# Separate instruction orders for the stages of a two-layer gated cross-attention kernel, and five PSUM copies on another engine

## The edit

Each engine's list gets its own order for five stages: `opening` (batches 0 to 2, written out group by group, with calls of batch 1 among those of batch 0 and so on), the loop body, `last_batch`, `between_layers` (the crossing) and `last_step` (the last experts); the order in `layer1_step` is new as well. Five copies out of PSUM in the crossing, `t1q_save` 0 to 2, `t2_save` 0 and `save_pt` of the last group, move from VectorE to ScalarE. Some waits are added where the new orders need them. The instructions are otherwise the same.

```diff
+        def batches(e, opening, step, last_batch):
+            opening()
             with e.Fori(3, B - 1) as i:
-                step(i, True, True, True)
-            step(B - 1, True, True, False)
+                step(i)
+            last_batch(B - 1)
...
# ScalarE: new functions
+            def t1q_save(b):
+                e.wait_ge(t1_done, b + 1)
+                wait_ge(e, sc_done, SG * b)
+                e.activation(QT1.rearrange("p t q -> p (t q)"), m1[:, :].bitcast(F16), ACT.Copy).then_inc(t1q_saved, 1)
...
+            def t2_save(b):
+                e.wait_ge(t2_done, b + 1)
+                wait_ge(e, st_done, SG * b)
+                e.activation(QT2.rearrange("p t q -> p (t q)"), m2[:, :].bitcast(F16), ACT.Copy).then_inc(t2_saved, 1)
...
+            def save_pt(b, g):
+                e.wait_ge(pt_done, GROUPS * b + g + 1)
+                wait_ge(e, o_done, GROUPS * b + g)
+                e.activation(PT[:, :], tq_bank[:, :], ACT.Copy).then_inc(pt_saved, 1)
...
# VectorE, crossing
-                t1q_save(0)
...
-                t1q_save(1)
-                t2_save(0)
...
# TensorE, opening
+            def opening():
+                project_q(0, 0)
+                project_k(0, 0)
+                project_v(0, 0)
+                turn_q(0, 0)
+                project_q(0, 1)
+                turn_k(0, 0)
+                project_k(0, 1)
+                scores(0, 0)
+                project_v(0, 1)
+                turn_q(0, 1)
+                project_q(0, 2)
+                turn_k(0, 1)
...
+                prep(1)
+                turn_p(0, 1)
+                values(0, 0)
+                project_v(1, 0)
+                project_q(1, 0)
+                sum_weights(1, 0)
+                turn_q(0, 3)
+                turn_k(0, 3)
...
# TensorE, loop body, first half
                 project_q(i, 0)
                 project_k(i, 0)
-                if prv:
-                    scores(i - 1, 3)
                 project_v(i, 0)
-                if prv:
-                    values(i - 1, 2)
-                    out_project(i - 1, 1)
+                scores(i - 1, 3)
+                values(i - 1, 2)
+                up(i - 2, 1)
+                gate(i - 2, 1)
                 turn_q(i, 0)
...
                 turn_k(i, 0)
...
                 project_q(i, 1)
                 project_k(i, 1)
+                turn_p(i - 1, 3)
+                turn_hidden(i - 2, 0)
+                out_project(i - 1, 1)
                 project_v(i, 1)
                 scores(i, 0)
...
+                values(i - 1, 3)
+                project_q(i, 2)
                 turn_q(i, 1)
                 turn_k(i, 1)
                 project_k(i, 2)
...
# TensorE, last experts
+            def last_step(i):
+                expert_gate(i - 1, 0)
+                expert_gate(i - 1, 1)
+                expert_up(i - 1, 0)
+                expert_gate(i - 1, 2)
+                expert_up(i - 1, 1)
+                hidden_turn(i - 1, 0)
+                expert_gate(i - 1, 3)
...
```

More of the change, by code:

```diff
@@ L309, in last, with steps @@
             return min(t, SLOTS - 1) if isinstance(t, int) else t
[L311 to L317 removed]
+        def batches(e, opening, step, last_batch):
+            opening()
             with e.Fori(3, B - 1) as i:
[L319 to L327 removed]
+                step(i)
+            last_batch(B - 1)
+        def steps(e, step, last_step):
+            for i in range(1, B):
+                step(i, i + 1 < B, i + 2 < B, i + 3 < B)
+            last_step(B)
         def load_kv(e, c):
@@ L548, in layer0_step, with last_batch, between_layers, layer1_step @@
                 normalise(i, 2)
[L549 to L565, removed]
+            def last_batch(i):
+                rms_q(i, 0)
+                rms_k(i, 0)
+                normalise(i - 1, 3)
+                rms_q(i, 1)
+                rms_k(i, 1)
+                ln_c(0)
+                normalise(i, 0)
+                rms_q(i, 2)
+                rms_k(i, 2)
+                ln_f(i - 1)
+                normalise(i, 1)
+                rms_q(i, 3)
+                rms_k(i, 3)
+                normalise(i, 2)
+            batches(e, opening, layer0_step, last_batch)
+            def between_layers(i):
+                ready_layer1()
+                add_bias(0)
+                ln_c(1)
+                normalise(i - 1, 3)
+                ln_f(i - 1)
+                ln_c(2)
+                ln_c(3)
+                ln_d(0)
+                add_bias(1)
+                add_bias(2)
+                add_bias(3)
+            between_layers(B)
+            def layer1_step(i, nxt, frt, far):
                 weights(i - 1)
@@ new lines, in save_pt, with opening @@
+            def save_pt(b, g):
+                e.wait_ge(pt_done, GROUPS * b + g + 1)
+                wait_ge(e, o_done, GROUPS * b + g)
+                e.activation(PT[:, :], tq_bank[:, :], ACT.Copy).then_inc(pt_saved, 1)
+            def opening():
+                split_hi0(0, 1, 0)
+                split_hi0(0, 1, 1)
+                square_q(0, 0)
+                split_hi0(0, 2, 0)
+                square_k(0, 0)
+                save_v(0, 0)
+                split_hi0(0, 2, 1)
+                split_hi0(0, 3, 0)
+                save_qt(0, 0)
+                square_q(0, 1)
+                save_kt(0, 0)
+                square_k(0, 1)
+                split_hi0(0, 3, 1)
+                split_hi0(0, 4, 0)
+                split_hi0(0, 4, 1)
+                exponentials(0, 0)
+                save_v(0, 1)
+                save_qt(0, 1)
+                square_q(0, 2)
+                save_kt(0, 1)
+                square_k(0, 2)
+                save_v(0, 2)
+                exponentials(0, 1)
+                abs_sum(0, 0)
+                save_qt(0, 2)
+                square_q(0, 3)
+                save_kt(0, 2)
+                square_k(0, 3)
+                save_v(0, 3)
+                prep(1)
+                split_hi0(0, 5, 0)
+                out_hi(0, 0)
+                gate_tanh(0)
+                exponentials(0, 2)
+                save_v(1, 0)
+                save_qt(0, 3)
+                save_kt(0, 3)
+                square_q(1, 0)
+                square_k(1, 0)
+                abs_sum(1, 1)
+                exponentials(0, 3)
+                out_hi(0, 1)
+                save_qt(1, 0)
+                save_kt(1, 0)
+                square_q(1, 1)
+                save_v(1, 1)
+                square_k(1, 1)
+                out_hi(0, 2)
+                split_hi0(0, 5, 1)
+                square_q(1, 2)
+                exponentials(1, 0)
+                save_qt(1, 1)
+                save_kt(1, 1)
+                square_k(1, 2)
+                out_hi(0, 3)
+                abs_sum(1, 2)
+                exponentials(1, 1)
+                save_v(1, 2)
+                save_qt(1, 2)
+                out_hi(1, 0)
+                square_q(1, 3)
+                square_k(1, 3)
+                save_kt(1, 2)
+                ffn_in_hi(0)
+                save_v(1, 3)
+                prep(2)
+                save_qt(1, 3)
+                out_hi(1, 1)
+                tanh_up(0, 0)
+                exponentials(1, 2)
+                square_q(2, 0)
+                square_k(2, 0)
+                save_kt(1, 3)
+                save_v(2, 0)
+                tanh_up(0, 1)
+                exponentials(1, 3)
+                save_qt(2, 0)
+                save_kt(2, 0)
+                out_hi(1, 2)
+                square_q(2, 1)
+                square_k(2, 1)
+                hidden_hi(0, 0)
+                save_qt(2, 1)
+                out_hi(1, 3)
+                exponentials(2, 0)
+                square_q(2, 2)
+                save_kt(2, 1)
+                square_k(2, 2)
+                save_v(2, 1)
+                hidden_hi(0, 1)
+                save_v(2, 2)
+                out_hi(2, 0)
+                exponentials(2, 1)
+                save_qt(2, 2)
+                save_kt(2, 2)
+                square_q(2, 3)
+                square_k(2, 3)
+                save_v(2, 3)
+                ffn_in_hi(1)
+                exponentials(2, 2)
+                tanh_up(1, 0)
+                prep(3)
+                save_qt(2, 3)
+                out_hi(2, 1)
+                save_kt(2, 3)
@@ L799, in layer0_step @@
-                split_hi0(i, 3, 1)
+                out_hi(i - 1, 3)
+                square_q(i, 2)
+                save_qt(i, 1)
+                save_kt(i, 1)
+                square_k(i, 2)
+                hidden_hi(i - 2, 1)
+                save_v(i, 2)
+                square_q(i, 3)
+                exponentials(i, 1)
+                save_qt(i, 2)
+                save_kt(i, 2)
+                square_k(i, 3)
+                out_hi(i, 0)
+                ffn_in_hi(i - 1)
+                save_v(i, 3)
@@ new lines, in layer0_step, with last_batch @@
+                exponentials(i, 2)
+                prep(i + 1)
+                save_qt(i, 3)
```

(361 more changed lines are left out.)

679 lines of the change are left out of this document (328 added, 351 removed).

## The computation

```python
x = x + jnp.tanh(g_xattn[0]) * _L0_xattn_ref(_layernorm(x, axis=-1), ctx_1024, L0_xattn_Wq, ...)
x = x + jnp.tanh(g_ffn[0]) * _L0_ffn_ref(_layernorm(x, axis=-1), L0_ffn_W_up, L0_ffn_W_gate, L0_ffn_W_down)
x = x + jnp.tanh(g_xattn[1]) * _L1_xattn_ref(_layernorm(x, axis=-1), ctx_1024, fside_BxSx2_0, ...)
x = x + jnp.tanh(g_ffn[1]) * _L1_ffn_ref(_layernorm(x, axis=-1), L1_ffn_gate_w, L1_ffn_w_gate, ...)

# _L0_xattn_ref: 16 heads of 128
q = rmsnorm((x @ Wq).reshape(B, Sq, H, D), gq)
k = rmsnorm((ctx @ Wk).reshape(B, Skv, H, D), gk)
v = (ctx @ Wv).reshape(B, Skv, H, D)
attn = softmax(einsum('bqhd,bkhd->bhqk', q, k) * scale); out = einsum('bhqk,bkhd->bqhd', attn, v) @ Wo

# _L0_ffn_ref: weights rounded to -s, 0, s with s = mean(|W|); hidden width 1024
hidden = silu(x @ wu.T) * (x @ wg.T); out = hidden @ wd.T

# _L1_xattn_ref: 32 heads of 8, rotary positions on q and k, softmax, output projection and bias

# _L1_ffn_ref: 8 experts of width 176, the two best of each token, weights of a softmax over the two
```

## Where the time went without the edit

| | |
|---|---|
| median of three runs | 594.53 us (592.65 to 594.91) |
| the profiled execution's own time | 594.87 us |
| its span | 592.9 us |
| TensorE (PE) busy | 524.7 us, 88% |
| VectorE (DVE) busy | 463.9 us, 78% |
| ScalarE (ACT) busy | 294.3 us, 50% |
| GpSimd (POOL) busy | 171.5 us, 29% |
| granted TensorE clock, mean | 0.971 |

### Profiler output for the unedited kernel

The page is one execution under the profiler, slowest core; times in us unless marked ns, Lnnn a source line. Parts: engine busy times, 40 slices in busy tenths (PEclk is TensorE's granted clock), DMA queues, the critical chain, the costliest instruction groups (busy, mean ns, idle before and its releaser), DMA issues.

```text
span 592.9 us, 11870 instructions
## 1 busy us (share of the span) xinstructions
PE 524.7 (88%) x4206; PEld 446.6 (75%) x4206; DVE 463.9 (78%) x988; ACT 294.3 (50%) x558; POOL 171.5 (29%) x304
## 2 busy tenths in 40 slices
PE   3687879899999999999998878878999999989977
PEld 2476668787888888888887766557887878878776
DVE  2787987887878787878788898789798887967454
ACT  4756535344545445454466544555464454633421
POOL 3685243243434443424343340001212010010010
PEclk9898989899999999999999997699999999999999
DMA  8910200000000000000033130000000000000000
GB/s 271 373 39 1 72 1 0 2 1 2 1 1 0 0 0 0 0 0 0 1 102 100 50 98 0 1 2 1 12 2 10 1 12 10 1 12 2 10 10 9
DMA packets 17069, 17.92 MB, mean 30 GB/s; under 512 B 2816, under 2 KB 14208, under 8 KB 17024
## 3 DMA queue, kind: packets, MB, share of 16 engines
q1 hardware_dynamic: 16592, 16.74, 9.1%
q10 hardware_dynamic: 432, 0.59, 0.3%
HBM read 16.27 MB, written 1.05 MB: 29 GB/s over the span
## 4 chain that ended last, share of the span: by engine, by line
PE 58%; DVE 22%; issue 8%; POOL 6%; ACT 4%; DMA 1%; DVEq 0%; SPq 0%; POOLq 0%; ACTq 0%
PE bank L1583 11%; PE bank L1589 11%; PE bank L1584 9%; PE bank L1585 9%; PE bank L1683 4%; POOL rs L472 4%; PE bank L1870 2%; PE bank L1650 2%; PE bank L1661 2%; DVE Mx L1222 2%; PE bank L1718 2%; PE bank L1840 2%; PE bank L1810 2%; DVE Ks L1076 2%; DVE ss L1044 2%
## 5 line engine op out<-in xcount | busy, mean ns | idle before, releaser
L472 POOL TENSOR_TENSOR rs<-rs,neg_half 128x4 f32<-128x4 f32 x64 | 65.5, 1024 | 5.0
L482 POOL TENSOR_TENSOR Pr<-Pr,rinv 128x512 f32<-128x512 f32 x32 | 34.3, 1071 | 64.2 <-DVE rinv L1091 64.2
L1583 PE MATMUL bank<-W1h,xfT 128*128 128x352 f32 (+1 forms) x128 | 47.0, 367 | 4.4 <-DVE QKT L1326 2.0
L650 ACT ACTIVATE Pr<-Pr 128x512 f32<-128x512 f32 x32 | 20.3, 634 | 60.2 <-DVE Pr L1066 60.2
L1222 DVE TENSOR_REDUCE Mx<-bank 128x4 f32<-128x512 f32 x64 | 43.7, 687 | 8.2 <-PE bank L1840 7.7
L736 ACT ACTIVATE V<-bank 128x512 f32<-128x512 f32 x64 | 38.3, 599 | 19.9 <-PE bank L1853 19.9
L470 POOL TENSOR_TENSOR rs<-ss,p_eps 128x4 f32<-128x4 f32 x64 | 12.8, 201 | 115.6 <-DVE ss L1044 115.6
L1585 PE MATMUL bank<-W1h,xfT 128*128 128x352 f32 (+1 forms) x128 | 41.5, 324 | 0.0
L1584 PE MATMUL bank<-W1l,xfT 128*128 128x352 f32 (+1 forms) x128 | 41.4, 323 | 0.0
L1583 PE MATMUL bank<-W1h,xaT 128*128 128x512 f32 (+1 forms) x80 | 34.8, 435 | 5.7 <-DVE W1l L940 3.7
L1583 PE MATMUL bank<-Woh,OTh 128*128 128x256 f32 x128 | 39.0, 305 | 0.8 <-DVE OTl L1082 0.8
(11 more groups left out here) (216 smaller groups left out, 1671.0 us busy)
## 6 DMA issues: line engine op xcount, KB each, us to landing
W1raw<-in_Wq SPq DMA_DIRECT2D x9, 256.0 KB, 5.7
Woraw<-in_Wo SPq DMA_DIRECT2D x4, 512.0 KB
W1raw<-in_e_gate SPq DMA_DIRECT2D x8, 176.0 KB, 2.5
W1raw<-in_e_up SPq DMA_DIRECT2D x8, 176.0 KB, 3.1
stage<-in_WuT SPq DMA_DIRECT2D x1, 1024.0 KB
stage<-in_WgT SPq DMA_DIRECT2D x1, 1024.0 KB
stage<-in_WdT SPq DMA_DIRECT2D x1, 1024.0 KB
out_x<-X SPq DMA_DIRECT2D x8, 128.0 KB, 1.7
```

Source lines behind the costliest of these rows:

```text
L472: e.tensor_tensor(rs[:, cols], rs[:, cols], neg_half[:, cols], ALU.pow).then_inc(rs_done, 1)
L482: e.tensor_tensor(Pr[:, :, :], Pr[:, :, :], rinv[:, :].unsqueeze(2).to_broadcast([P, HG, P]), ALU.mult).then_inc(norm_done, 1)
L1583: e.matmul(out, lh, rh, start=start, stop=False)
```

## Forecast, written ahead of the run

The prediction took the loop over batches 3 to 6 to be bound by TensorE, with the room at the ends. Its terms, 8 + 5 + 2 + 2 + 1 = 18 us off 594.5, gave 576.5, said as 577 us, range 566 to 590.

## Timing with the edit

Change in run time: -5.9%.

The changed kernel takes 558.75 us in the median of 4 runs (557.76 to 562.77), against 594.72 us for the kernel before; the ratio is 0.9406, 95% interval 0.9368 to 0.9445. That is 36 us less, twice what was forecast. The profiled execution (557.76 us) had a mean granted clock of 0.988, the slowest of the four 0.972.

A forecast was written before the change was run, and what follows sets the result against it.

The forecast's parts named there:

- The loop: Batches 3 to 6, bound by TensorE with about 6 us of gaps: may give 0.5 us a batch, 2 us.
- The opening: First 96 us and batch 2: next projections set between a projection and its transpose pack TensorE tighter, about 8 us less.
- The crossing: Between the layers: five copies leave VectorE, freeing some 4 us; maxima start sooner; with new interleaving 5 us less.
- The last batch: Last batch, behind the loop: 1 us less.
- The last experts: Last stretch: second gate issued ahead of the first up-projection, shorter TensorE pauses behind the activation; 2 of 7.0 us idle.
- The steps of layer 1: Steps of layer 1: the new order gives nothing.
- The way to the other side: In-order queues cost TensorE 1.5 us per batch and step, 15 us; opening gains 5, crossing 3: 601.5 us; slower: 0.09.

## Review

### Why the prediction was wrong: right in direction, half in size

**Main cause.** The kernel got faster because the new orders of the opening and the loop keep TensorE from waiting. In the traces the opening gave 15.7 us and the four loop batches 10.6 us of 37.2 us. With the opening's old order put back alone the kernel took 574.25 us and with the loop's old body put back alone 570.8 us (the kernel before took 596.78 us beside them), against 558.75 us changed and 594.72 us before in the first comparison.

A smaller part goes with TensorE's clock, whose mean granted value was 0.971 in the trace before and 0.988 in the trace after. Thirteen executions of the kernel before ranged from 591.4 us at 0.983 to 598.82 us at 0.957; at that rate, an estimate, the clock makes some 5 of the 37.2 us. They lie in the opening and the crossing: in the loop the clock was 1.00 in both. Whether the new orders are what raised the clock was not tested.

**The loop, forecast 2 us, measured 10.6: the step that failed.** The forecast took the busy row for the time that the matmuls need: TensorE was busy 37.31 of 38.8 us in each batch, which leaves about 6 us of gaps in the four together, and no order removes matmuls; half a microsecond a batch seemed ample. The new order made a batch 36.20 us, below the old busy time, at the same clock of 1.00. The old busy row held 1.1 us of waits too short to show. From the start of one block (a run of matmuls of one kind) to the start of the next, the four blocks that transpose scaled queries, each with the wait behind it, account for 1.8 of the 2.6 us. Of these, 1.3 us lie behind the fourth, where the transpose of the keys waited for the next batch's inputs; 0.5 us lie behind the second and third, where VectorE finished scaling the keys 0.06 us before TensorE used them (after the change it is 0.53 us ahead in the second group). The other 0.8 us are spread over many blocks and were not traced to single waits. Filling the largest hole alone in the old loop by swapping the waiting transpose with the gate product of the feed-forward gave only 0.5 us a batch (38.33 us); putting the transpose back in the new loop cost 1.7 us a batch (37.90 us). So no single call carries the gain; how much each engine's list carries was not tested.

**The opening, forecast 8 us, measured 15.7: mis-sized.** The forecast set the next projections between a projection and the transpose that needs its scaling, so that TensorE waits less for scaled queries. That mechanism was right: this wait fell from 9.4 to 5.0 us, and the wait for the first normalised batch stayed near its length (5.7 and 5.4 us). But idle time fell by 9.8 us in all, among it 4.2 us of waits for the next batch's inputs, and busy time by 5.9 us, for the same matmuls. A part of the latter is the clock, which the forecast left out. The mean granted clock there rose from 0.94 to 0.99. Read as a mixture of 2.4 and 1.2 GHz, that is an estimate of 2 x 0.06 x 136.6 = 16 us at the lower level before and 2 x 0.01 x 120.9 = 2 us after. The clock differs between executions of the same order, so the size of its part is seen in two other traces, with the same granted clock in both: the old opening in the kernel before with two calls of its loop swapped, and the new opening in the changed kernel with the two swapped back (busy time over the opening):

```profile
0.00:134.07 134.07, 101.77 (x627) 86.24 (x627) 102.26 (x181) 70.49 (x116) 61.37 (x87) 0.97 0.26 84
0.00:121.43 121.43, 99.64 (x626) 85.16 (x627) 105.75 (x182) 69.36 (x116) 62.98 (x87) 0.97 0.28 93
```

At a clock of 0.97 the new order takes 12.6 us less, 10.5 us of idle and 2.1 us of busy time. So some 3 of the 15.7 us come with the clock. The forecast's idle time was counted in the first 96 us alone; batch 2 behind them gained 3.4 us (42.6 to 39.2). With batches 0 to 2 in the new loop's order but not mixed, only 5 of the 15.7 us were left (571.3 us in all; the kernel before took 592.58 beside it): most of the gain is in starting batch 1 inside batch 0 and in the places of the weights' splits, which were not tested apart.

**The crossing, forecast 5 us, measured 7.0.** The forecast took VectorE for the fullest engine there and counted that the five copies that move to ScalarE free some 4 us of it, so that its maxima come sooner. That VectorE is the fullest held (busy 49.6 of 60.6 us, TensorE 48.9). The 4 us did not rest on a copy: the row of 0.82 us that was quoted for one is a multiplication of the rotary step. The copies took 0.69 us each on VectorE, 3.4 us for the five, near the 4 us assumed. TensorE's wait for VectorE's maxima fell from 3.5 to 1.2 us, as forecast. Put back on VectorE, with the new order kept, the copies raised that wait to 3.3 us again and made the crossing 56.85 us against 53.6 changed and 60.6 before; as untouched crossings vary up to 55.4 us, the move is worth 1.4 to 3.3 us. The rest, some 4 us, is the order and in part the clock, 0.86 before and 0.90 changed: a crossing in the new order at 0.87 took 55.4 us.

**The last batch, forecast 1 us, measured 3.0:** too small, as the loop's term was; the cause was not tested apart. **The last experts, forecast 2 us, measured 0.7:** their 7 us of idle time were read from a stretch that began in the seventh step; from their true start TensorE idles 5.8 us before and 5.1 after. **The steps of layer 1, forecast 0, measured 0.3:** right, but no reason was given for it, and the busy share alone (TensorE busy 24.9 of 25.6 us in a full step before) said as much of the loop, where it misled.

**The way to the other side** (lists on four engines that meet so that TensorE waits 1.5 us more in each batch) did not come. That such a price is real is shown by one call moved in the new loop, which cost 1.7 us a batch.

### What to carry to other kernels

A stage in which TensorE looks 96% busy can still hold 7% of waits: compare the time from block to block with the best that the same block shows elsewhere, and look whether the producer ends just as the consumer starts. Order the in-order lists so that each product with a long chain behind it (here projection, square, sum, root, scaling) is issued early and used late; and give a pipeline's first batch work of the next batch, since a good steady-state order alone kept 5 of the opening's 15.7 us. Compare stages at the same granted clock before a gain is put down to the order: the clock made some 3 of these 15.7 us. In a stage that has no gaps left, price a new wait in full; in one that has many, filling one gap may give back less than half.

### What the runs showed that was not expected

A 128x1024 f16 copy out of PSUM took 0.69 us on VectorE and 1.02 us on ScalarE, so four of the five moved copies cost ScalarE more than they spared VectorE. In the crossing's trace it still paid 1.4 to 3.3 us; ScalarE, busy 35.2 of the 53.6 us, had room. The copy of the kernel before (timeline, VectorE):

```profile
348.40 0.69 DVE L1214 COPY stage<-bank 128x1024 f16<-128x1024 f16 x1
```

And that of the kernel after (timeline, ScalarE; in brackets its idle time before and what ended it):

```profile
312.21 1.02 ACT L836 ACTIVATE stage<-bank 128x1024 f16<-128x1024 f16 x1 [0.26 <-PE bank L2158]
```

The length of the crossing varied between 53.6 and 55.4 us for the same new code, with the granted clock there between 0.90 and 0.87, and between 60.6 us at 0.86 and 63.1 us at 0.81 for the old.
